# A two-layer graph network on 50,000 nodes: statistics of half the nodes in the edge pass, joint small operations in the update, one power for two units in the walk

## The chip, the core and the metric

The kernel runs on one NeuronCore of a Trainium2 chip. Its engines are TensorE (PE; its weight loads are listed as PEld), VectorE (DVE), ScalarE (ACT), GpSimd (POOL) and SyncE (SP), each with its own in-order stream of instructions; they wait for each other on semaphores. The metric is the device time of one execution in microseconds, the median of several runs.

## What is computed

Two layers over the same 50,000 nodes and 50,000 edges (`src`, `dst`, sorted by `dst`), each on a normalised and rectified copy of the node rows, with a residual:

```python
h = relu(layernorm(x))
pred = relu(h[src] @ W1 + b1) @ W2 + b2          # layer 0: 128 features
res  = x_child[dst] - pred                        # an index past the last child takes the last
agg  = segment_sum(res, src) / max(count(src), 1)
y    = h + agg @ Wu + bu
x    = x + (layernorm_core(y) * gamma + beta)
h   = relu(layernorm(x))                          # layer 1
msg = l2_normalize(concat(h[src], edge_attr))     # 128 + 64 features per edge
agg = segment_sum(msg, dst) / max(count(dst), 1)
x   = x + l2_normalize(agg @ W.T + b)
```

## The kernel before

Nodes are padded to 98 units of 512 rows (`G` = 4 tiles of 128). Most edges point at the last child, so layer 0 gathers child rows for a part of the edges only and counts the others.

- **Set-up** (to 127.4 us). Child rows are multiplied by `Wu` and written out as three bf16 parts, edge keys are prepared, `sum0` is zeroed by DMAs of ScalarE's queue. `row_terms` (9 rows by 512, fp32) holds the constant rows that a matmul adds to a unit's `y`: four copies each of the last child's row and of the bias row, each in its own block of 128 columns, and `bu`. SP fills it last, by the twelve DMAs of L501 to L506, and waits for them.
- **Layer 0** (127.4 to 640.8). 36 units of 512 edges in turns of four. POOL gathers child rows (L390) and scatter-adds the sums of each unit (L401); VectorE compares keys (`compare`, L854) one unit ahead of TensorE's sums (`sum_quad`, L371), ScalarE copies them (L382). SP loads the keys four units ahead (`load_keys`, L408). The first turn has extra work by its `opening(r)`, seven turns have `side(n, c)`: they rank the edges by destination for layer 1. At the end VectorE works out counts, their inverse (L979) and the plan of the walk, one dependent operation after another up to L1027; meanwhile `weight`, `has` and `far` are transposed and stored as tables (`last_weights`, `has_rows`, `far_rows`).
- **Update stage** (640.8 to 1440.2). One software-pipelined step per unit, in a loop of eight steps; a number such as `STATS_X` says how many units ahead of the last operation a part of the step works. VectorE's step in order: y from the sums and a PSUM bank (L1272, four operations), the reciprocals of three roots (L1264 twice, L1284), statistics of y (L337), z (L1294), x + beta (L1302), x1 (L1314), the shift (L1321), statistics of x1 and of x (L337: bn_stats; L345: bn_aggr), the message's last column (L1341). ScalarE: copies of transposes, squares, h (L1434), act (L1442), h1 (L1452), scaled messages (L1460), and three square roots at the end of the step (L1413). TensorE: transposes (L1353, L1361), norms (L1369), the row terms in fp32 (L1378), the MLP (L1381, L1383), h added to y by an fp32 product with the identity (L1386), messages (L1394), projection (L1401). POOL scatters the edge records into the order of the walk.
- **Walk** (1449.6 to 2308.6). For each unit of 512 sorted edges ScalarE's queue loads records (`rec_in`), POOL gathers node messages (L1541, four per unit, three units ahead), ScalarE copies the first nodes (L1675) and sums squares (L1682 to L1689, one unit ahead), POOL raises the squared lengths to -1/2 (L1549, 128 by 4), ScalarE scales the messages into a ring of 32 tiles (L1698). VectorE and TensorE go through 784 steps in groups of eight: fill the node numbers of a group (L1560, which waits for the messages that the group needs), one-hot matrices (L1574), one matmul (L1648) and one accumulation (L1584) per step. SP stores finished sums.
- **Output stage** (2311.3 to the end): edge part of the product, normalisation, residual, store.

Of the kernel before, what the change touches and what calls it, by code (L numbers as in the profile page):

```python
# [42 lines left out]
G = 4  # L43
# [32 lines left out]
TERMS = 2 * G + 1  # L76
# [88 lines left out]
def build(nc, x, src_cols, dst_cols, src_rows, dst_quads, dst_turned, edges, child_t, w1, b1, w2_t, b2, wu, bu,  # L165
          gamma, beta, wn_t, we_t, b, out):
    with ExitStack() as ctx:
# [28 lines left out]
        last_weights, has_rows = table("last_weights", TILES, P), table("has_rows", TILES, P)  # L196
# [19 lines left out]
        row_terms = sb("row_terms", [TERMS, UNIT])  # L216
# [23 lines left out]


# [98 lines left out]
        def norm_sums(dve, st, mv, u, bn_done, var_ready):  # L340

            dve.wait_ge(bn_done, u.r + 1)
            dve.nop(nofuse=True)
            for k in range(G):
                ins = nc.vector.bn_aggr(mv[:, u.c, k, :], st[:, u.c, k, :])  # L345
            ins.then_inc(var_ready, 1)
# [65 lines left out]
        with ExitStack() as phase:  # L412
# [4 lines left out]
            row_s = sb("row_s", [1, 2 * D], scope=phase)  # L417
# [12 lines left out]
            split_step, row_ready, row_copied, row_put = (sem("set_" + n) for n in (  # L430
                "split_step", "row_ready", "row_copied", "row_put"))
# [29 lines left out]
            def _(sp):  # L461
# [13 lines left out]
                sp.dma_start(we_s[EC:EC + 1, :], b.partition_broadcast(1)).then_inc(ld_small, 16)  # L475

# [22 lines left out]
                sp.wait_ge(row_copied, 1)  # L499
                sp.wait_ge(zero_set, 1)  # L500
                for k in range(G):  # L501
                    block_k = slice(k * D, (k + 1) * D)
                    sp.dma_start(row_terms[k:k + 1, block_k], row_s[:, 0:D]).then_inc(row_put, 16)
                    sp.dma_start(row_terms[G + k:G + k + 1, block_k],
                                 row_s[:, D:2 * D]).then_inc(row_put, 16)
                    sp.dma_start(row_terms[2 * G:TERMS, block_k],  # L506
                                 bu.partition_broadcast(1)).then_inc(row_put, 16)
# [3 lines left out]
                sp.wait_ge(ld_small, 16 * 3)  # L511
# [56 lines left out]
            def _(dve):  # L568
# [85 lines left out]
                chunks(dve, chunk)  # L654

# [71 lines left out]
        with ExitStack() as phase:  # L727
# [3 lines left out]
            def ob2(name, shape, dt=F32):  # L731
# [25 lines left out]
            keys = pb("keys", [P, 4, UNIT], I32)  # L757
            take, put = pb("take", [P, 4, G], I32), pb("put", [P, 4, G], I32)
# [7 lines left out]
            weight_out_s, has_out_s = pb("weight_out_s", [P, G, P]), pb("has_out_s", [P, G, P])  # L766
# [5 lines left out]
             weight_out) = (  # L772
# [3 lines left out]
                    "cnt_step", "weight_ready", "weight_turned", "weight_copied", "weight_out"))  # L776
# [5 lines left out]
            def _(sp):  # L782
# [6 lines left out]
                def opening(r):  # L789
                    if r == UNROLL - 1:  # L790
# [23 lines left out]
                for n, (t, rows) in enumerate(((last_weights[:, :], weight_out_s),  # L814
                                               (has_rows[:, :], has_out_s), (far_tiles, far_out_s))):
                    sp.wait_ge(weight_copied, n + 1)
                    for k in range(G):
                        sp.dma_start(t[k * WT:(k + 1) * WT, :], rows[0:WT, k, :]).then_inc(weight_out, 16)
                sp.wait_ge(weight_out, 16 * 3 * G)
# [17 lines left out]
            def _(dve):  # L837
# [72 lines left out]
                def side(n, c):  # L910
# [14 lines left out]
                    for q in range(*REST_PARTS[c]):  # L925
                        rest_hots(dve, turns, n * SIDE_REST + (q + FIRST_SIDE_REST - SIDE_REST), q % 2,
                                  rest_hot_p, rest_hot_t)

                nc.vector.memset(lo_t[:, 1, :, :], 0.0)
# [1004 lines left out]
```

## Time and profile before

| | us |
|---|---|
| timed runs | 2575.19, 2569.45, 2575.19 |
| their median | 2575.19 |
| the profiled execution's own time | 2578.0 |
| its span | 2576.3 |

| engine | busy us | share of the span |
|---|---|---|
| TensorE | 1971.4 | 77% |
| VectorE | 1819.4 | 71% |
| POOL | 1420.7 | 55% |
| ScalarE | 1334.5 | 52% |

The shares are means over stages with different limits, so the rows below go stage by stage. "Busy" is the union of an engine's instructions; instructions of one engine overlap in their pipeline, so the cost of one more is better read from start to next start than from its duration. What stands behind "<-" in an idle time is what ended it; "issue" means that the engine waited for nothing that the profile shows. PEclk is the clock granted to TensorE, 1.00 being 2.4 GHz and 0.50 being 1.2 GHz.

### The profile page before, as it was taken

To read this page: it belongs to the slowest core of one execution; us is meant where nothing else is said; L and a number is where in the kernel's file an instruction comes from. 1 tells how busy PE (TensorE), PEld (TensorE's weight loads), DVE (VectorE), ACT (ScalarE), POOL (GpSimd) and SP (SyncE) were. 2 spreads that over 40 slices of the span, in tenths; PEclk is the share of its full clock that TensorE was granted. 3 is DMA by queue.
4 is the path that set the end of the run, shared out by engine and by line. 5 is a ranking of instruction groups with operands and counts; after the bars stand their busy time and mean duration, and the time that the engine had idled before them with its cause. 6 is when DMAs were issued, how large, how long until landed. Compare 5 with 4: busy or idle time off the path is not lost. (4 is left out here: it accounts for less than half of the span.)

```text
span 2576.3 us, 54205 instructions
## 1 busy us (share of the span) xinstructions
PE 1971.4 (77%) x10387; PEld 1471.6 (57%) x10416; DVE 1819.4 (71%) x7596; ACT 1334.5 (52%) x4998; POOL 1420.7 (55%) x1409
## 2 busy tenths in 40 slices
PE   4437788882899999999998256676776667769998
PEld 3325555562577676667777234444444444449998
DVE  6586666657899999999999034555555555657888
ACT  1101222220598888888888355555543333108888
POOL 1088888886165555555556688888875543001111
PEclk8566666666899999999999556676666766775555
DMA  6844444445355555555554323344443433239998
GB/s 231 323 89 76 86 80 79 86 71 79 97 154 159 149 150 152 152 154 153 155 160 143 76 64 86 94 105 106 110 113 90 103 93 85 68 98 283 310 305 272
DMA packets 315046, 350.30 MB, mean 136 GB/s; under 512 B 85572, under 2 KB 228397, under 8 KB 313085
## 3 DMA queue, kind: packets, MB, share of 16 engines
q1 hardware_dynamic: 208045, 246.28, 31.7%
q0 software_dynamic: 52928, 63.19, 13.1%
q10 hardware_dynamic: 53904, 39.21, 5.0%
q14 instruction: 140, 1.15, 0.2%
q8 instruction: 29, 0.48, 0.1%
HBM read 191.37 MB, written 157.16 MB: 135 GB/s over the span
## 5 line engine op out<-in xcount | busy, mean ns | idle before, releaser
L1252 POOL DMA_INDIRECT rec<-up_edge_s,up_put x392 | 410.5, 1047 | 363.1 <-issue 264.5
L1541 POOL DMA_INDIRECT l_raw<-node_msg,l_raw x392 | 404.8, 1033 | 113.6 <-issue 102.6
L1698 ACT ACTIVATE l_msgs<-l_raw,l_inv_len 128x193 f32<-128x193 f32 x392 | 146.4, 445 | 402.3 <-POOL l_inv_len L1549 181.6
L1648 PE MATMUL ps_b<-l_msgs,l_hots 128*128 x392 | 175.0, 544 | 202.8 <-DVE l_sums L1584 202.3
L401 POOL DMA_INDIRECT sum<-l_combined,l_put x144 | 246.2, 1710 | 46.8 <-issue 44.6
L390 POOL DMA_INDIRECT l_taken<-child_proj,l_take x148 | 166.2, 1123 | 162.0 <-DVE l_take L844 117.2
L1648 PEld LDWEIGHTS ps_b<-l_msgs,l_hots 128*128 128x128 f32 x392 | 90.1, 283 | 280.1 <-issue 279.6
L1584 DVE SCALAR_TENSOR_TENSOR l_sums<-l_sums,keep,ps_b 128x194 f32 x196 | 81.7, 417 | 198.5 <-issue 118.7
L1648 PE MATMUL ps_a<-l_msgs,l_hots 128*128 x392 | 156.0, 495 | 72.9 <-DVE l_hots L1574 45.4
L371 PE MATMUL ps_sum<-l_taken,l_marks 128*128 128x128 bf16 x1080 | 112.2, 297 | 118.3 <-DMA l_taken<-child_proj,l_take 118.3
L1849 PE MATMUL ps_sum<-we_s,out_edge_t 65*128 65x128 f32 x784 | 187.4, 421 | 0.0
L1648 PE MATMUL ps_cnt<-l_msgs,l_hots 128*128 x392 | 157.4, 498 | 34.3 <-DVE l_sums L1584 30.2
L1849 PEld LDWEIGHTS ps_sum<-we_s,out_edge_t 65*128 65x128 f32 x784 | 179.2, 334 | 0.0
L1549 POOL TENSOR_TENSOR l_inv_len<-l_len,l_minus_half 128x4 f32<-128x4 f32 x98 | 107.9, 1101 | 127.5 <-ACT l_len L1689 114.4
L371 PEld LDWEIGHTS ps_sum<-l_taken,l_marks 128*128 128x128 bf16 x1080 | 104.6, 139 | 126.2 <-issue 115.8
L382 ACT COPY l_combined<-ps_sum 128x512 f32<-128x512 f32 x36 | 21.1, 585 | 274.7 <-PE ps_sum L371 232.2
L1434 ACT ACTIVATE up_y_s<-up_x_s,up_shift_x,up_rs_x 128x128 f32<-128x128 f32 x392 | 161.9, 493 | 0.0
L1648 PEld LDWEIGHTS ps_a<-l_msgs,l_hots 128*128 128x128 f32 x392 | 89.9, 276 | 112.8 <-issue 101.8
L1648 PE MATMUL ps_c<-l_msgs,l_hots 128*128 x392 | 149.3, 477 | 1.2
L1764 POOL TENSOR_TENSOR out_res_s<-out_res_s,kept 128x128 f32<-128x128 f32 x50 | 24.2, 484 | 226.2 <-ACT out_res_s L1872 226.2
L1648 PEld LDWEIGHTS ps_cnt<-l_msgs,l_hots 128*128 128x128 f32 x392 | 87.5, 270 | 88.0 <-issue 79.6
L1381 PE MATMUL ps_b<-up_ht_s,w_s 128*128 128x512 f32 x196 | 116.4, 677 | 27.1 <-ACT up_ht_s L1419 26.8
(286 smaller groups left out, 5533.9 us busy)
## 6 DMA issues: line engine op xcount, KB each, us to landing
sum<-l_sums SPq DMA_DIRECT2D x98, 388.0 KB
out_s_s<-sum SPq DMA_DIRECT2D x98, 388.0 KB, 4.7
node_msg<-up_msg_s SPq DMA_DIRECT2D x98, 258.0 KB, 2.7
sum<-zeros_big ACTq DMA_DIRECT2D x14, 1792.0 KB, 9.6
up_x_s<-in_x SPq DMA_DIRECT2D x98, 256.0 KB, 3.3
up_s_s<-sum SPq DMA_DIRECT2D x98, 256.0 KB, 3.0
out<-out_res_s SPq DMA_DIRECT2D x98, 256.0 KB, 3.6
up_edge_s<-in_edges SPq DMA_DIRECT2D x98, 132.0 KB, 3.3
```

The lines of the kernel that those rows point to most:

```text
L371: ins = nc.tensor.matmul(ps_sum[u.c2][:, to * D:(to + 1) * D], marks[:, u.c2, SQ[b] + to * P:SQ[b] + (to + 1) * P], rows[:, u.c, b, part * ...
L390: nc.gpsimd.indirect_dma_start(rows[:, u.c, k, :], None, source[:, :], bass.IndirectOffsetOnAxis(ap=take[:, u.c, k:k + 1], axis=0)).then_i ...
L401: nc.gpsimd.indirect_dma_start(target[:, :], bass.IndirectOffsetOnAxis(ap=put[:, u.c, k:k + 1], axis=0), combined[:, u.c2, k * D:(k + 1) * ...
L1252: nc.gpsimd.indirect_dma_start(rec[:, :], bass.IndirectOffsetOnAxis(ap=put[:, u.c4, k:k + 1], axis=0), edge_s[:, u.c4, k * RW:(k + 1) * RW ...
L1381: nc.tensor.matmul(ps_b[:, :], w1_s[:, :], ht_s[:, :], start=True, stop=False)
L1434: ins = nc.scalar.activation(y_s[:, u.c, cols], x_s[:, u.c, cols], ACT.Relu, bias=shift_x[:, u.c, k:k + 1], scale=rs_x[:, u.c, k:k + 1])
L1541: nc.gpsimd.indirect_dma_start(raw[:, u.c, k, 0:TW], None, node_msg[:, :], bass.IndirectOffsetOnAxis(ap=raw[:, u.c, k, TW + EC:TW + EC + 1 ...
L1549: nc.gpsimd.tensor_tensor(inv_len[:, u.c4, :], len2[:, u.c4, :], minus_half[:, :], ALU.pow).then_inc(inv_ready, 1)
L1584: nc.vector.scalar_tensor_tensor(out=at, in0=at, scalar=keep[:, bass.ds(k, 1)], in1=step_banks[c % 4][:, 0:MW], op0=ALU.mult, op1=ALU.add) ...
L1648: nc.tensor.matmul(step_banks[c % 4][:, 0:MW], hots[:, h % 2, c, :], msgs[:, bass.ds(slots[c], MW)], start=True, stop=True).then_inc(step_ ...
L1698: nc.scalar.activation(msgs[:, (u.c * G + k) * MW:(u.c * G + k) * MW + TW + EC], raw[:, u.c, k, 0:TW + EC], ACT.Copy, scale=inv_len[:, u.c ...
L1849: ins = nc.tensor.matmul(edge_banks[u.c2][:, k * D:(k + 1) * D], edge_t[:, u.c2, k * P:(k + 1) * P], we_s[:, :], start=True, stop=True)
```

## The change

- Set-up: the twelve DMAs into `row_terms` go. `bu` is loaded beside the two other constant rows, and VectorE splits the three rows into three bf16 parts (`row_parts`).
- Layer 0: in the first step of the first turn SP copies the parts into a bf16 `row_terms` of 51 rows with 60 DMAs. In the seven turns with side work SP loads x of the 49 even units, VectorE takes their statistics, ScalarE collects them. At the end ScalarE takes one root, and VectorE one reciprocal and one shift over all even units, ahead of the plan; VectorE also splits the weights into three bf16 parts, and one bf16 table (`term_rows`) takes the place of `last_weights` and `has_rows`.
- Update stage: statistics of x for odd units only; one root and one reciprocal per step in place of three of each; the row terms as one bf16 pass of 51 rows behind the transposes; h enters y by a transpose in place of the product with the identity; four loads of weights per unit in place of three.
- Walk: one power for two units, at odd steps; gathers four units ahead (three before), record loads six (five), casts and squares two (one).

The diff, cut to its core:

```diff
-TERMS = 2 * G + 1
+SPLIT = 3
+TERMS = SPLIT * (4 * G + 1)
+EVEN = UNITS // 2
+EVEN_SIDE = EVEN // SIDES
+EVEN_PARTS = ((0, 2), (2, 4), (4, 6), (6, 7))
...
-                for k in range(G):
-                    block_k = slice(k * D, (k + 1) * D)
-                    sp.dma_start(row_terms[k:k + 1, block_k], row_s[:, 0:D]).then_inc(row_put, 16)
...
-                sp.wait_ge(row_put, 16 * 3 * G)
...
+                for p in range(SPLIT):
+                    if p:
+                        dve.wait_ge(row_split, 2 * p - 1)
+                        nc.vector.tensor_tensor(row_s[:, :], row_s[:, :], row_parts[:, p - 1, :],
+                                                ALU.subtract).then_inc(row_split, 1)
+                        dve.wait_ge(row_split, 2 * p)
+                    nc.vector.tensor_copy(row_parts[:, p, :], row_s[:, :]).then_inc(row_split, 1)
...
                 def opening(r):
+                    if r == 0:
+                        for q in range(SPLIT):
+                            for k in range(G):
+                                block_k = slice(k * D, (k + 1) * D)
+                                for p in range(4):
+                                    row = q * 4 * G + k * 4 + p
...
+                                    sp.dma_start(row_terms[row:row + 1, block_k],
+                                                 row_parts[:, q, part]).then_inc(terms_in, 16)
...
+                    for j in range(*EVEN_PARTS[c]):
+                        sp.wait_ge(x_seen, n * EVEN_SIDE + (j + (1 if j < 4 else 0) - EVEN_SIDE))
+                        sp.dma_start(flat(x_s[:, j % 4, :, :]), group(x, n * (2 * EVEN_SIDE) + (2 * j - 2 * EVEN_SIDE))
+                                     ).then_inc(x_in[j % 4], 16)
...
+                        for k in range(G):
+                            ins = nc.vector.bn_stats(st_even[:, j % 2, k, :], x_s[:, j % 4, k, :])
+                        ins.then_inc(x_seen, 1)
...
+                            ins = nc.vector.bn_aggr(mv_turn[:, j, k, :], st_even[:, j % 2, k, :])
...
+                dve.wait_ge(even_root, 1)
+                nc.vector.reciprocal(rs_even[:, :], rs_even[:, :]).then_inc(even_inv, 1)
+                dve.wait_ge(even_inv, 1)
+                nc.vector.scalar_tensor_tensor(
+                    out=shift_even[:, :], in0=mv_even[:, :, :, 0].rearrange("p e k -> p (e k)"), scalar=-1.0,
+                    in1=rs_even[:, :], op0=ALU.mult, op1=ALU.mult)
+                dve.wait_ge(weight_copied, 1)
+                for p in range(SPLIT):
...
                 dve.wait_ge(row_step, 7)
                 dve.wait_ge(reached_in, 16)
...
-                        for n, t in enumerate((last_weights, has_rows)):
-                            sp.dma_start(weight_s[n * G:(n + 1) * G, u.c4, :],
-                                         t[bass.ds(u.r * G, G), :]).then_inc(w_in[u.c4], 16)
+                        for q in range(SPLIT):
+                            sp.dma_start(weight_s[q * 4 * G:(q + 1) * 4 * G, u.c4, :],
+                                         term_rows[bass.ds(u.r * (4 * G), 4 * G), :]).then_inc(w_in[u.c4], 16)
...
+                def invert(at):
...
+                        dve.wait_ge(roots, inverted(at))
+                        c = (at.c - 1) % WIDE
+                        nc.vector.reciprocal(rs[:, c, kinds, :], sd[:, c, kinds, :]).then_inc(inverses, 1)
...
-                    if u := at.ahead(STATS_X):
+                    if (u := at.ahead(STATS_X)) and u.c % 2:
                         dve.wait_ge(x_in[u.c], u.n * 16 + 16)
                         norm_stats(x_s[:, u.c, :], st_x, u, bn_x, dve)
...
-                        nc.tensor.matmul(proj_bank[u.c2][:, :], weight_s[:, u.c4, :], row_terms[:, :],
-                                         start=True, stop=False)
...
                             nc.tensor.matmul(proj_bank[u.c2][:, k * D:(k + 1) * D],
-                                             ht_s[:, k * P:(k + 1) * P], ident[:, :],
-                                             start=False, stop=False)
+                                             ht_s[:, k * P:(k + 1) * P], ident[:, :], is_transpose=True,
+                                             start=(k == 0), stop=False, skip_group_check=True)
+                        nc.tensor.matmul(proj_bank[u.c2][:, :], weight_s[:, u.c4, :], row_terms[:, :],
+                                         start=False, stop=False, skip_group_check=True)
...
+                    if kinds:
+                        nc.scalar.activation(sd[:, at.c, kinds, :], mv[:, at.c, kinds, :, 1], ACT.Sqrt,
+                                             bias=eps_col[:, 0:1]).then_inc(roots, 1)
...
-                    if u := at.ahead(3):
+                    if u := at.ahead(4):
                         if due(u.n):
                             pool.wait_ge(msg_ready, (u.r - 7) * G)
...
-                    if u := at.ahead(0):
+                    if (u := at.ahead(0)) and u.c % 2 and due(u.r):
                         pool.wait_ge(squared, u.r + 1)
                         pool.nop(nofuse=True)
-                        nc.gpsimd.tensor_tensor(inv_len[:, u.c4, :], len2[:, u.c4, :], minus_half[:, :],
-                                                ALU.pow).then_inc(inv_ready, 1)
+                        nc.gpsimd.tensor_tensor(
+                            inv_len[:, u.c4 - 1:u.c4 + 1, :].rearrange("p u k -> p (u k)"),
+                            len2[:, u.c4 - 1:u.c4 + 1, :].rearrange("p u k -> p (u k)"), minus_half[:, :],
+                            ALU.pow).then_inc(inv_ready, 1)
...
+                def pairs(u, d):
+                    return u.n * (WIDE // 2) + (u.c + d) // 2 + 1
...
-                    if u := at.ahead(5):
+                    if u := at.ahead(6):
...
-                    if u := at.ahead(1):
+                    if u := at.ahead(2):
...
-                            act.wait_ge(inv_ready, u.r - 3)
+                            act.wait_ge(inv_ready, pairs(u, -4))
...
-                        act.wait_ge(inv_ready, u.r + 1)
+                        act.wait_ge(inv_ready, pairs(u, 0))
```

## Rows read from the trace of the kernel before

**Rows 1.** Windows: length; busy PE, PEld, DVE, ACT, POOL; PEclk, DMA share, GB/s.

```profile
127.40:640.80 513.40, 357.19 (x2679) 252.04 (x2707) 356.67 (x1338) 95.21 (x165) 412.37 (x292) 0.66 0.45 80
640.80:1440.20 799.40, 748.45 (x4410) 557.59 (x4410) 723.32 (x4215) 655.35 (x1961) 435.93 (x490) 0.91 0.51 147
1449.60:2308.60 859.00, 556.04 (x1568) 364.87 (x1568) 456.35 (x1081) 343.61 (x1764) 514.19 (x495) 0.66 0.37 91
```

**Rows 2.** Groups by line, ScalarE, 750:1380: busy, mean ns | idle before, releaser.

```profile
L1413 ACT ACTIVATE up_sd<-up_mv,eps_col 128x4 f32<-128x4 f32 x81 | 24.1, 297 | 52.0 <-DVE up_mv L345 51.8 <-issue 0.3
```

**Rows 3.** Windows inside the update stage: its ramp, and its steady part.

```profile
690.00:695.00 5.00, 5.00 (x27) 4.39 (x25) 5.00 (x25) 2.96 (x9) 0.00 (x0) 0.66 0.13 28
...
750.00:1380.00 630.00, 604.30 (x3635) 451.00 (x3635) 593.30 (x3476) 536.81 (x1615) 359.16 (x405) 0.94 0.53 153
```

**Rows 4.** Groups by line, VectorE, 750:1380, same columns.

```profile
L337 DVE BATCH_NORM_STATS2 up_st_x<-up_x_s 128x6 f32<-128x128 f32 x324 | 67.7, 268 | 0.0
...
L1272 DVE SCALAR_TENSOR_TENSOR up_y_s<-up_s_s,inv_cnt,ps_c 128x128 f32<-128x128 f32 x164 | 46.0, 342 | 33.6 <-issue 32.1 <-PE ps_c L1401 1.0
```

**Rows 5.** Waits, 1455:1600, then 1600:1900: us, times, longest.

```profile
DVE l_nodes L1560 <- ACT l_msgs L1698: 69.7, 9, 29.7
...
DVE l_nodes L1560 <- ACT l_msgs L1698: 5.0, 2, 2.7
```

**Rows 6.** Waits, layer 0, 200:600, same columns.

```profile
DVE l_marks L854 <- PE ps_sum L371: 56.8, 16, 8.4
```

**Rows 7.** Timeline, SP's queue, end of set-up: start, duration.

```profile
124.64 0.43 SPq L506 DMA_DIRECT2D row_terms<-in_bu  x1
```

**Rows 8.** Windows at the end of set-up.

```profile
122.00:124.00 2.00, 0.00 (x0) 0.00 (x0) 0.00 (x0) 0.00 (x0) 0.00 (x0) 0.50 0.65 259
```

**Rows 9.** Timeline, VectorE, one update step: start, duration.

```profile
1068.48 0.14 DVE L1264 RECIPROCAL up_rs_x<-up_sd_x 128x4 f32<-128x4 f32 x1
1068.54 0.84 DVE L337 BATCH_NORM_STATS2 up_st_y<-up_y_s 128x6 f32<-128x128 f32 x4
...
1070.34 0.68 DVE L1302 TENSOR_TENSOR up_x_s<-up_x_s,beta_s 128x512 f32<-128x512 f32 x1
...
1072.00 0.15 DVE L1321 SCALAR_TENSOR_TENSOR up_shift_x<-up_mv_x,up_rs_x 128x4 f32<-128x4 f32 x1
1072.07 0.86 DVE L337 BATCH_NORM_STATS2 up_st<-kept 128x6 f32 x4
...
1073.13 0.83 DVE L337 BATCH_NORM_STATS2 up_st_x<-up_x_s 128x6 f32<-128x128 f32 x4
1073.89 0.35 DVE L345 BATCH_NORM_AGGREGATE up_mv<-up_st 128x2 f32<-128x6 f32 x4
1074.17 0.34 DVE L345 BATCH_NORM_AGGREGATE up_mv_x<-up_st_x 128x2 f32<-128x6 f32 x4
1074.43 0.12 DVE L1341 TENSOR_TENSOR up_msg_s<-up_len_s,up_rs 128x4 f32<-128x4 f32 x1
```

**Rows 10.** Timeline, VectorE, end of layer 0.

```profile
625.12 2.60 DVE L979 RECIPROCAL inv_cnt<-inv_cnt 128x392 f32<-128x392 f32 x1
```

**Rows 11.** Groups by line, TensorE, 750:1380.

```profile
L1386 PE MATMUL ps_c<-ident,up_ht_s 128*128 128x128 f32 x322 | 60.0, 343 | 0.0
...
L1353 PE MATMUL ps_a<-ident,up_y_s 128*128 128x128 f32 x324 | 48.6, 273 | 0.0
L1378 PE MATMUL ps_e<-row_terms,up_weight_s 9*128 9x512 f32 x81 | 45.5, 640 | 0.0
...
L1383 PE MATMUL ps_b<-up_far_s,one_row 1*128 1x512 bf16 x80 | 32.7, 408 | 0.0
```

**Rows 12.** Timeline, POOL, start of the walk: start, duration.

```profile
1454.67 1.01 POOL L1541 DMA_INDIRECT l_raw<-node_msg,l_raw  x1 [3.61 <-DMA l_raw<-rec]
...
1474.55 1.07 POOL L1549 TENSOR_TENSOR l_inv_len<-l_len,l_minus_half 128x4 f32<-128x4 f32 x1
...
1480.60 1.05 POOL L1549 TENSOR_TENSOR l_inv_len<-l_len,l_minus_half 128x4 f32<-128x4 f32 x1
```

More of the change, by code:

```diff
@@ L789, in opening @@
                 def opening(r):
+                    if r == 0:
[4 more added lines that the diff above has]
+                                    row = q * 4 * G + k * 4 + p
+                                    part = slice(0, D) if p < SPLIT else slice(D, 2 * D)
+                                    sp.dma_start(row_terms[row:row + 1, block_k],
+                                                 row_parts[:, q, part]).then_inc(terms_in, 16)
+                                row = SPLIT * 4 * G + q
+                                sp.dma_start(row_terms[row:row + 1, block_k],
+                                             row_parts[:, q, 2 * D:3 * D]).then_inc(terms_in, 16)
                     if r == UNROLL - 1:
@@ L968, in _ @@
                 nc.vector.tensor_tensor(rec_rows[:, :], start_f[:, :], row_i[:, 3, :], ALU.add).then_inc(row_step, 1)
+                for c in range(3):
+                    dve.wait_ge(keys_in[c], turns * 16 + 16)
                 dve.wait_ge(cnt_closed, 1)
@@ L1189, in x1_of, with inverted, odds, slot @@
                 return kept[:, bass.ds(u.place, 1), :].rearrange("p a f -> p (a f)") if u.stays else x1_s[:, u.d, :]
+            def inverted(at):
+                return 1 if isinstance(at.r, int) and at.r == 2 - STATS_X else at.r + STATS_X - 2
+            def odds(u):
+                return u.n * (WIDE // 2) + (u.c + 1) // 2
+            def slot(u, ahead):
+                return (u.c - ahead) % WIDE
+            def rooted(at):
+                units = at.ahead(STATS_1), at.ahead(Y), at.ahead(STATS_X)
+                kinds = [kind for kind, u in enumerate(units) if u and (kind != OF_X or u.c % 2)]
+                return slice(kinds[0], kinds[-1] + 1) if kinds else None
             def run(eng, step, lead):
@@ L1409, in _, with root @@
             def _(act):
-                def root(mv, sd, u, var_ready, root_ready):
-                    act.wait_ge(var_ready, u.r + 1)
-                    nc.scalar.activation(sd[:, u.c, :], mv[:, u.c, :, 1], ACT.Sqrt,
-                                         bias=eps_col[:, 0:1]).then_inc(root_ready, 1)
+                def root(at):
+                    kinds = rooted(at)
+                    for kind, ahead, ready in ((OF_1, STATS_1, var_1), (OF_Y, Y, var_y), (OF_X, STATS_X, var_x)):
+                        if (u := at.ahead(ahead)) and kinds and kinds.start <= kind < kinds.stop:
+                            act.wait_ge(ready, odds(u) if kind == OF_X else u.r + 1)
+                    if kinds:
+                        nc.scalar.activation(sd[:, at.c, kinds, :], mv[:, at.c, kinds, :, 1], ACT.Sqrt,
+                                             bias=eps_col[:, 0:1]).then_inc(roots, 1)
                 def step(at):
```

184 lines of the change are left out of this document (109 added, 75 removed).

## The prediction

> **What bounds the kernel now.** I read the stages first [rows 1]: layer 0 runs to 640.8 us, the update stage takes 799.4 us, the walk 859.0 us; the output stage behind them is not touched. The set-up ends where layer 0 begins.
>
> Then each stage's own limit. In the update stage I took the steady part, 750 to 1380 us, which holds 81 units (the count of any once-per-unit row [rows 2]), so 7.78 us per unit. VectorE is busy 593.30 of 630 us [rows 3], and its only idle time of size is 32.1 us of "issue" ahead of L1272 [rows 4], at the ends of the eight-unit loop: together 625 of 630. So VectorE sets the pace: 7.32 us of work and 0.46 us around it. TensorE is close behind (604.30, 7.46 per unit), ScalarE further (536.81, 6.63 per unit) [rows 3].
>
> The walk has two limits. From 1455 to 1600 us VectorE waits 69.7 us for messages (L1698); from 1600 to 1900 only 5.0 us for the same line [rows 5]. So the messages, and behind them POOL's gathers and powers, set the start; later the chain of the 784 sum steps does, and POOL only runs ahead.
>
> In layer 0 POOL's indirect DMAs set the pace (412.37 of 513.40 us [rows 1]) and VectorE has slack: it waits 56.8 us in 200 to 600 us ahead of its comparisons, L854, for TensorE alone [rows 6]. Only the plan at the end of the layer is a serial VectorE chain.
>
> **Set-up.** The twelve small DMAs into row_terms (L503 to L506), SP's last work, go. The last is issued at 124.64 us [rows 7], and layer 0 begins at 127.4. The zeroing of sum0 still moves 259 GB/s in 122 to 124 us [rows 8], so the block can't end much before 124.4: **-3 us**, between -4 and 0. The three-way split of the row terms adds five operations on one partition at the end of VectorE's stream, whose own work ends well before these DMAs; it costs nothing, and at most a microsecond if VectorE were last.
>
> **Layer 0.** SP gets 60 small DMAs in the first turn, between the keys of unit 4 and of unit 5. At the 0.43 us of the last old one [rows 7] they take 26 us. A unit takes about 14 us (513.40 us for 36), and keys are loaded four units ahead, so some 56 us cover them; beyond 0.9 us each they would show. VectorE gets the statistics of 49 even units: 0.76 us for four bn_stats and 0.26 for four bn_aggr, the pitches of the same operations in the update stage [rows 9], 50 us in all. The wait of 56.8 us [rows 6] covers them, since the comparison runs a unit ahead of the scatter that uses it. The 49 loads of 256 KB add 12.5 MB to a stage with 0.45 of its DMA share in use [rows 1]. I take **+1**, with 0 to +4 as bounds.
>
> The tail is different: new work stands on VectorE in front of the plan that ends the layer, queued in order. One reciprocal over 196 columns is half of L979's 2.60 us for 392 [rows 10], 1.3; the shift about 0.3; three copies and two subtractions of 512 columns at L1302's 0.68 [rows 9], 3.4. The wait for the turned weights (four transposes and a copy) passes behind the reciprocal and the shift. **+5**, between +3 and +8. The stores of the new table pass under the rest of the plan.
>
> **Update stage, VectorE.** For an even unit four bn_stats of x (0.76 from start to next start), four bn_aggr (0.26) and the shift (0.07) go, 1.09 us [rows 9]; for every unit two of three reciprocals go at 0.06 each (the second is like the row shown), 0.12. So an even step falls from 7.32 to 6.11 us of work, an odd one to 7.20, mean 6.66: 0.67 saved per unit. Of 98 units I count 93, five being ramp: **62 us at most**.
>
> **Update stage, the others.** ScalarE loses two of its three square roots of 0.297 us [rows 2] and is left with 6.03 us. TensorE loses two fp32 instructions of 640 ns (L1378) and about eight of 0.30 to 0.34 (L1386; the row of the other bank is alike), 1.28 + 1.3; it gains one bf16 pass of 512 columns like L1383, 0.41, and four transposes like L1353, 0.60 per unit [rows 11]. That leaves 7.46 - 2.58 + 1.01 = 5.9 us. So VectorE stays the bound, but in even steps by only 0.1 us over ScalarE. The joint root waits for the last of three sums, and the joint reciprocal stands behind L1272 of the next step, whose four operations cover the root. I take off 0.1 us for each of the 46 even steps: 62 - 5 = **-57**, between -40 (ScalarE and the hand-overs hold even steps at 6.6) and -66. SP's fourth small load per unit is no bound. The ramp: unit 0 needs no statistics of its own in this stage, two VectorE groups of 1.02 less with their hand-overs, **-2**, between -3 and 0.
>
> **Walk.** Gathers are 1.26 us apart, and the first power comes after 16 of them, 1454.67 to 1474.55 us; the next power 6.05 us later, four gathers and a power on [rows 12]. With the change the first power (units 0 and 1) comes after 24 gathers, 10 us later; unit 0's messages are 10 us late, unit 1's about 8 since ScalarE does them in order. Then a pair of units takes 8 x 1.26 and one power in place of 12.1. No row shows a power of eight columns. If it costs the 1.05 us of four columns [rows 12], a pair gains 1.05; if twice that, nothing. The messages bind until some 1650 us, about 15 pairs. So the walk ends between 10 - 16 = -6 and +10; halfway, 0.5 us gained per pair, it is **+2**, and I take that, since the rows are equally far from both ends. Loads and squares further ahead cost no instruction; ScalarE's casts and squares now wait for the power of the pair before, which is long done. Where the chain of sum steps binds, nothing changes.
>
> The row has 1.05 us for four columns [rows 12]. The Trainium skill's GPSIMD Engine Reference (section 3.1, Elementwise: side-by-side cycle accounting) gives about 2.6 cycles per element and core for a two-input operation, beside a fixed dispatch; by it four more columns would be nearly free, the walk would come to about -6 and the sum to some 8 us less. No run shows the eight columns yet.
>
> **Sum.** -3 + 1 + 5 - 57 - 2 + 2 = -54 us. The profiled execution took 2578.0 us (span 2576.3), 2.8 us over the median of the three runs, so 2524 in a profile like it and **2521 us** against the median of 2575.19.
>
> **Rivals.**
> A, forecast: VectorE keeps the bound, 2521.
> B, even steps gain little: ScalarE and TensorE hand each other ht_s, act_s and the banks within a step, and ScalarE already waits 51.8 us in 81 steps for VectorE's sums [rows 2]. If that ring takes 7.5 us per step, the stage gains 0.28 x 93 = 26 us instead of 57, which gives 2552. For it: ScalarE is within 0.1 us of VectorE. Against it: no wait of VectorE on TensorE of any size stands ahead of L1272 [rows 4].
> C, the statistics moved into layer 0 fall on its path. If VectorE's wait there only follows POOL's pace in another place, the 50 us come back in full and the time is 2571, no difference. Against it: they need neither POOL nor its queue, and the comparison is a unit ahead.
> D, slower: TensorE's clock. The granted clock is 0.91 in the update stage, where TensorE is busy 94% of the time, and 0.66 in layer 0 and in the walk, where it is busy 70% and 65% [rows 1]. With 5.9 us of 7.2 it would stand at 82%, between them. At 0.66 its 5.9 us (at the 0.94 of the steady part) become 8.4, 0.62 over today's step: +58 instead of -57, and 2636 in all. It eats into the gain below 0.77 and makes the kernel slower than today below 0.71 (5.9 x 0.94 / 7.78). Against it: at a lower clock TensorE is busier again, and in 690 to 695 us, at 0.66, both TensorE and VectorE were busy 5.00 of 5 us [rows 3], so VectorE was not starved there.
> The Trainium skill's page TensorE: Matmul & The Clock Gate (section HAM oscillation: how this bites in real kernels) says that gaps between groups of matmuls bring the clock down and that the cost of getting it back is paid each time; by that rule rival D is the outcome, 2636.
> E, the pairing doesn't do what it says: a power of eight columns costs two, and the late start stays, walk +10: 2529, inside the forecast's range.
>
> **How the numbers follow.** A with E 0.76 (range 2503 to 2540), B 0.11, C 0.05, D 0.08. The range leaves out C, D and a little of both ends: low is the bounds of the sum taken together but for some 3 us (-66 - 6 and the small terms), high takes in B: **2503 to 2556**. About 0.3%, 8 us, is what a measurement of this kernel can tell from no change. Faster by more: A and B, 0.87. Within: most of C, 0.05. Slower: D and the rest, 0.08.
>
> **What would show it.** Update stage: bn_stats of x half as many, VectorE's steps alternating near 6.1 and 7.2 us of work, "issue" ahead of L1272 still near 32 us, and the stage near 740 us. Rival B shows as waits of VectorE on TensorE at L1272 or on ScalarE's root; D as a granted clock under 0.77 there with VectorE under 90%. Layer 0 should grow by 5 to 7 us between its start and the update stage; tens of microseconds more there, with the waits ahead of L854 not shrinking, are C. In the walk the first power should start 30 us after the first gather, and its duration at eight columns decides E. The prediction is wrong above all if the update stage doesn't lose 40 us or more.

## The result, and the profile after

The changed kernel takes 2560.26 us (median of six runs) where the kernel before takes 2573.81 in runs beside it: a ratio of 0.9947, 95% interval 0.9932 to 0.9961. It is faster by 14 us, not by the 54 forecast, and 2560 lies above the range of 2503 to 2556. The profiled execution has a span of 2557.8 us against 2576.3, 18.5 less (that of before, 2578.0 us, lay 4 us above the median of its runs); the stages below add up to it.

| stage | before, us | after, us | difference | forecast |
|---|---|---|---|---|
| set-up | 127.4 | 123.0 | -4.4 | -3 |
| layer 0 | 513.5 | 522.5 | +9.0 | +6 |
| update stage | 808.7 | 773.9 | -34.8 | -59 |
| walk, to its last sum | 858.5 | 867.9 | +9.4 | +2 |
| rest | 268.1 | 270.5 | +2.4 | 0 |

A stage is counted here from its first computing instruction to that of the next, so the update stage holds some 9 us of ends that the window of [rows 1] leaves out.

Windows of the changed kernel: length; busy us of PE, PEld, DVE, ACT, POOL; granted clock, DMA share, GB/s. The first three answer to [rows 1], the last to the steady window of [rows 3].

```profile
123.00:645.50 522.50, 356.94 (x2679) 250.50 (x2707) 418.50 (x1737) 97.92 (x174) 411.78 (x292) 0.65 0.52 104
645.50:1419.40 773.90, 676.92 (x3920) 494.33 (x3920) 666.25 (x3583) 608.62 (x1769) 430.38 (x490) 0.89 0.53 153
1419.40:2287.30 867.90, 560.66 (x1568) 367.94 (x1568) 455.83 (x1080) 342.98 (x1764) 483.60 (x446) 0.66 0.37 90
720.00:1350.00 630.00, 574.93 (x3384) 418.16 (x3383) 572.91 (x3092) 522.16 (x1523) 372.17 (x422) 0.91 0.56 162
```

In the steady part VectorE's idle time has grown from 37 to 57 us in 630, though its work per unit fell, and the clock is 0.91 in place of 0.94. The groups by line of VectorE there (busy, mean ns | idle before, and what ended it) say where:

```profile
L1372 DVE SCALAR_TENSOR_TENSOR up_y_s<-up_s_s,inv_cnt,ps_c 128x128 f32<-128x128 f32 x172 | 48.2, 342 | 32.3 <-issue 25.8 <-PE ps_c L1495 5.1
L1372 DVE SCALAR_TENSOR_TENSOR up_y_s<-up_s_s,inv_cnt,ps_e 128x128 f32<-128x128 f32 x168 | 47.1, 342 | 15.2 <-PE ps_e L1495 13.8
...
L345 DVE BATCH_NORM_STATS2 up_st_x<-up_x_s 128x6 f32<-128x128 f32 x172 | 36.0, 270 | 0.0
...
L1436 DVE TENSOR_TENSOR up_msg_s<-up_len_s,up_rs 128x4 f32<-128x4 f32 x85 | 13.1, 155 | 8.2 <-ACT up_len_s L1571 7.4
```

The statistics of x are halved, as they should be, x172 for 85 units [rows 4]. The "issue" time is less, 25.8 us. New are 18.9 us ahead of L1372 for TensorE's L1495 (1.0 before [rows 4]), and 7.4 us ahead of L1436 for ScalarE's root of the norms. The joint root itself, ScalarE's groups:

```profile
L1511 ACT ACTIVATE up_sd<-up_mv,eps_col 128x12 f32<-128x12 f32 x43 | 13.1, 304 | 29.9 <-DVE up_mv L353 29.8
L1511 ACT ACTIVATE up_sd<-up_mv,eps_col 128x8 f32<-128x8 f32 x42 | 12.8, 304 | 29.3 <-DVE up_mv L353 28.2
```

Its operation costs hardly more at 8 or 12 columns (304 ns) than one of the three did at 4 (297 [rows 2]).

### The profile page after: what moved, and what is told of

Read it like the earlier page. It is cut to its first block and busy times, and to the rows that moved or that the text cites. A ratio compares the mean times of both kernels' runs of the same rounds, so it can differ in the third digit from the quotient of the medians.

```text
span 2557.8 us, 53480 instructions
## 1 busy us (share of the span) xinstructions
PE 1903.5 (74%) x9897; PEld 1408.5 (55%) x9926; DVE 1823.6 (71%) x7368; ACT 1288.4 (50%) x4815; POOL 1383.3 (54%) x1360
## 5 line engine op out<-in xcount | busy, mean ns | idle before, releaser
L1639 POOL DMA_INDIRECT l_raw<-node_msg,l_raw x392 | 397.6, 1014 | 234.5 <-issue 214.5
L1488 PE MATMUL ps_sum<-wn_s,up_h1t_s 128*128 128x128 f32 x784 | 135.2, 325 | 9.4 <-ACT up_h1t_s L1524 9.4
L1488 PEld LDWEIGHTS ps_sum<-wn_s,up_h1t_s 128*128 128x128 f32 x784 | 114.3, 224 | 34.4 <-issue 34.4
```

What stands on the lines that cost most here:

```text
L1488: ins = nc.tensor.matmul(msg_bank[u.c2][:, k * D:(k + 1) * D], h1t_s[:, u.c2, k * P:(k + 1) * P], wn_s[:, :], start=True, stop=True)
L1639: nc.gpsimd.indirect_dma_start(raw[:, u.c, k, 0:TW], None, node_msg[:, :], bass.IndirectOffsetOnAxis(ap=raw[:, u.c, k, TW + EC:TW + EC + 1 ...
```

## Experiments

Times in one profile are compared stage by stage; ratios are to the kernel before, run on the same chip. Each starts from the changed kernel or, where that is said, from another experiment, and the diff is against that. The update stage varies even where its code is the same: 773.9 us in the changed kernel, 777.2 and 785.9 in two runs that alter only the walk (experiment 4), 778.8 in one that alters only layer 0 (experiment 5). So a difference of less than some 12 us between two profiles shows nothing about this stage by itself.

**1. The wait at the end of a step.** A stretch of the changed kernel behind its last loop, where the steps stand one after another in the program ("straight" below), VectorE and then ScalarE (start, duration):

```profile
1321.69 0.34 DVE L353 BATCH_NORM_AGGREGATE up_mv<-up_st_x 128x2 f32<-128x6 f32 x4
...
1321.99 1.11 DVE L1372 SCALAR_TENSOR_TENSOR up_y_s<-up_s_s,inv_cnt,ps_c 128x128 f32<-128x128 f32 x4
...
1327.83 0.34 DVE L353 BATCH_NORM_AGGREGATE up_mv<-up_st 128x2 f32<-128x6 f32 x4
1328.38 0.17 DVE L1436 TENSOR_TENSOR up_msg_s<-up_len_s,up_rs 128x4 f32<-128x4 f32 x1 [0.21 <-ACT up_len_s L1571]
1328.49 1.12 DVE L1372 SCALAR_TENSOR_TENSOR up_y_s<-up_s_s,inv_cnt,ps_e 128x128 f32<-128x128 f32 x4
```

```profile
1322.14 0.30 ACT L1511 ACTIVATE up_sd<-up_mv,eps_col 128x12 f32<-128x12 f32 x1 [0.79 <-DVE up_mv L353]
...
1328.06 0.19 ACT L1571 ACTIVATE up_len_s<-ps_cnt 128x4 f32<-128x4 f32 x1
```

An even step runs from 1321.99 to 1328.49, 6.50 us. ScalarE cannot start it before VectorE's last sums of x at 1321.69 (its joint root waits for them), works without a gap to 1328.06, and only there computes the norms that VectorE's last operation, L1436, waits for until 1328.38. The even step is as long as ScalarE's; the others of this stretch take 6.49 to 6.55 us.

ScalarE's root of the norms moved up, behind the copy of h1's transpose:

```diff
                         nc.scalar.copy(h1t_s[:, u.c2, :], tr1_bank[:, :]).then_inc(h1t_ready, 1)
+                    if u := at.ahead(0):
...
+                        nc.scalar.activation(len_s[:, u.c2, :], n2_bank[:, u.c2 * G:(u.c2 + 1) * G],
+                                             ACT.Sqrt).then_inc(len_ready, 1)
...
-                    if u := at.ahead(0):
...
-                        nc.scalar.activation(len_s[:, u.c2, :], n2_bank[:, u.c2 * G:(u.c2 + 1) * G],
-                                             ACT.Sqrt).then_inc(len_ready, 1)
                     root(at)
```

> The changed kernel with one thing moved: ScalarE takes the root of the message norms (len_s) right behind the copy of the transposed h1, not at the end of its step. Ring theory: VectorE's last operation of a step waits for that root, which stands near the end of ScalarE's step, and ScalarE's step itself cannot begin before VectorE's last sums of the step before (the joint root waits for all three); so an even step lasts as long as ScalarE's 6.1 us and the hand-overs, 6.49 instead of 6.1. Then even steps in the straight part fall to about 6.2, the 7.4 us of waits of VectorE for that root in 630 us go, and the update stage (773.9 us) loses 10 to 16 us. Clock theory alone (TensorE's slow step behind the loop's end is what ate the gain): even steps of the straight part stay at 6.5 and the stage moves by less than 4 us.

Measured: 2546.08 us, ratio 0.9872 (0.9855 to 0.9890, against 0.9947 for the changed kernel); update stage 758.7 us, 15 less. A second run with this early root (experiment 4) has 762.3, so both lie under the four of 773.9 to 785.9 without it. VectorE in the same run:

```profile
1324.42 1.12 DVE L1372 SCALAR_TENSOR_TENSOR up_y_s<-up_s_s,inv_cnt,ps_c 128x128 f32<-128x128 f32 x4
...
1330.58 0.12 DVE L1436 TENSOR_TENSOR up_msg_s<-up_len_s,up_rs 128x4 f32<-128x4 f32 x1
1330.63 1.10 DVE L1372 SCALAR_TENSOR_TENSOR up_y_s<-up_s_s,inv_cnt,ps_e 128x128 f32<-128x128 f32 x4
```

The even step is 6.21 us, and no wait stands ahead of L1436. The ring theory holds for this part. The clock theory isn't refuted: 10.7 and 8.7 us of waits for TensorE ahead of L1372 remain in the 630 us of that run.

**2. TensorE's clock.** The waits for TensorE come in single long steps. Four of the eight loops have one behind the loop's end (8.0 to 8.8 us), and five more (8.2 to 8.6 us) stand elsewhere. One behind a loop's end, in the changed kernel: VectorE's loop ends, TensorE, VectorE, and the windows of the two steps.

```profile
1060.23 1.16 PE L1495 MATMUL ps_c<-neg_wc_s,up_act_s 128*128 128x128 f32 x8
...
1073.65 2.05 PE L1473 MATMUL ps_b<-up_ht_s,w_s 128*128 128x512 f32 x2 [3.36 <-ACT up_ht_s L1517]
...
1079.61 1.92 PE L1495 MATMUL ps_c<-neg_wc_s,up_act_s 128*128 128x128 f32 x8
```

```profile
1066.24 1.12 DVE L1372 SCALAR_TENSOR_TENSOR up_y_s<-up_s_s,inv_cnt,ps_c 128x128 f32<-128x128 f32 x4 [3.52 <-issue]
...
1081.76 1.12 DVE L1372 SCALAR_TENSOR_TENSOR up_y_s<-up_s_s,inv_cnt,ps_c 128x128 f32<-128x128 f32 x4 [1.61 <-PE ps_c L1495]
```

```profile
1066.30:1073.00 6.70, 3.68 (x32) 3.39 (x30) 6.47 (x34) 3.09 (x13) 2.87 (x5) 0.87 0.36 119
1073.00:1081.80 8.80, 8.15 (x28) 5.47 (x29) 7.19 (x41) 6.25 (x19) 3.82 (x5) 0.51 0.60 174
```

VectorE issues nothing for 3.52 us at the end of its loop, ScalarE's root waits for the sums behind it, and TensorE for ScalarE's copy: it is idle for 3.36 us. Behind that gap the granted clock is 0.51, so at its lower level of 1.2 GHz nearly throughout; the projection L1495 takes 1.92 us in place of 1.16, and VectorE waits 1.61 us for it. The step lasts 8.81 us, where an odd one takes 7.1. The Trainium skill's page TensorE: Matmul & The Clock Gate (HAM oscillation: how this bites in real kernels) says that a wait between groups of matmuls, if it is long enough, lowers the clock and that the cost is paid each time; these rows agree, with 3.36 us idle and 0.51 behind it.

```diff
+                    if at.c == 1 and due(at.r):
+                        for _ in range(10):
+                            nc.tensor.matmul(ps_b[:, 0:D], ident[:, :], wn_s[:, :], start=True, stop=True)
                     if u := at.ahead(MLP):
                         pe.wait_ge(w_in[u.c4], u.n4 * 64 + 64)
```

> The changed kernel with ten small matmuls (identity by wn, into ps_b before it is rewritten) put into TensorE's step behind the loop's end, where it idles 3.4 us for ScalarE. They add nothing to the result. Clock theory: the granted clock no longer falls to 0.51 in the step behind, its instructions don't double, the one step in eight of 8.3 to 8.8 us falls to about 7.2, the clock of the steady part rises from 0.91 to 0.95 or more, and the update stage loses 8 to 12 us. Ring theory alone: that step stays above 8, and the stage is the same or, by the added matmuls, up to 5 us longer.

Measured: 2563.48 us, ratio 0.9932 (0.9911 to 0.9954), no gain; stage 778.0.

```profile
720.00:1350.00 630.00, 591.91 (x3598) 440.13 (x3596) 573.39 (x3082) 522.34 (x1520) 366.02 (x420) 0.92 0.56 162
```

Neither expectation fits. The step behind the loop's end took 7.2 to 7.4 us in all eight loops, but eight steps of 8.2 to 8.5 stand elsewhere, where there were five, and the clock stayed at 0.92. So the gap at the loop's end isn't the only place where the clock falls. A guess is that TensorE, with less work, waits in every step. The next run fills every step, on top of the early root:

```diff
+                    if (u := at.ahead(MLP)) and due(u.r):
+                        for _ in range(3):
+                            nc.tensor.matmul(ps_b[:, 0:D], ident[:, :], wn_s[:, :], start=True, stop=True)
```

> The early root of the norms, and three small matmuls (identity by wn into ps_b before it is rewritten; they add nothing to the result) in every step ahead of TensorE's wait for ht, about 0.9 us per step. Clock theory: busier, TensorE keeps its clock; the granted clock of the steady part goes from 0.92 to 0.94 or more, the steps above 8 us vanish, and the stage falls from 758.7 to about 748. If instead the clock falls whatever fills that gap, the added work only lengthens TensorE's slow steps: stage 765 or more.

```profile
720.00:1350.00 630.00, 602.86 (x4015) 466.99 (x4014) 588.63 (x3194) 540.01 (x1574) 384.81 (x439) 0.95 0.58 167
```

Measured: 2537.06 us, ratio 0.9855 (0.9836 to 0.9874); stage 752.5 against 758.7 with the early root alone, which is within the variation of the stage, and the two ratios overlap. What the run does show is the clock, 0.95 against 0.92, and where the long steps are: only behind the loop's end, 8.0 to 8.8 us in all eight loops. The expectation that they vanish was wrong there.

**3. What the statistics were worth.** All statistics of x back in the update stage:

```diff
-                return u.n * (WIDE // 2) + (u.c + 1) // 2
+                return u.r + 1
...
-                    if (u := at.ahead(ROOT_X)) and u.c % 2:
+                    if u := at.ahead(ROOT_X):
...
-                    if (u := at.ahead(STATS_X)) and u.c % 2:
+                    if u := at.ahead(STATS_X):
```

> The changed kernel with the statistics of x taken for all units in the update stage (joint root and reciprocal stay; the statistics of layer 0 are still taken but not used). By VectorE's work alone, as the sum had it, every even step gets 1.09 us back: +50 us, stage 824. Ring theory: even steps only go from 6.49 to the 7.1 of the odd ones, 0.62 x 46 = +28 us, stage about 802.

Measured: 2595.46 us, ratio 1.0075 (1.0059 to 1.0091); stage 814.7, 41 us more than the changed kernel's, between the two expectations.

```profile
720.00:1350.00 630.00, 571.65 (x3206) 417.59 (x3205) 585.12 (x3285) 497.75 (x1444) 346.35 (x397) 0.87 0.53 152
```

The comparison with the kernel before asks for more. This run has the same statistics there, fewer small operations on VectorE and ScalarE, and less work on TensorE (busy 571.65 us against 604.30 [rows 3], with the row terms behind the transposes), and yet its stage is no shorter: 814.7 against 808.7. The 6 us are within the variation, and the two differ in more than TensorE's work, so this alone names no cause. The granted clock is 0.87, against 0.94 [rows 3]. Filled as above:

> The run with all statistics in the update stage (814.7 us, 6 us longer than before the change although it has less work on three engines), with three small matmuls per step ahead of TensorE's wait for ht. Clock theory: what made it longer than before is the clock, 0.87 against 0.94, since TensorE was given less work; filled up, the clock is 0.94 or more again, the steps of 8.1 to 8.6 us inside the loop vanish but for the one behind its end, and the stage falls to 795 to 800, under the 808.7 of before. If TensorE's work and clock don't matter here, it stays at 812 or more.

```profile
720.00:1350.00 630.00, 588.61 (x3725) 441.18 (x3724) 590.12 (x3320) 498.44 (x1459) 349.54 (x403) 0.94 0.54 155
```

Measured: ratio 1.0047 (1.0032 to 1.0062), stage 804.6: 10 us back, clock 0.94, between the two expectations; the step behind the loop's end stayed at 7.8 to 8.5 us. Work added to TensorE went with a shorter stage, as the clock theory has it. But 10 us are within the variation of the stage, and the two ratios touch; the test that stands clear of both is experiment 6.

**4. The walk.** POOL in the changed kernel, and VectorE's waits for messages in its first 75 us (in all, times, longest): the first power comes 29.9 us after the first gather, against 19.9 [rows 12], and the second 11.7 us later. The last line has the waits of the kernel before in its own first 75 us.

```profile
1424.55 1.01 POOL L1639 DMA_INDIRECT l_raw<-node_msg,l_raw  x1 [3.64 <-DMA l_raw<-rec]
...
1454.48 1.69 POOL L1647 TENSOR_TENSOR l_inv_len<-l_len,l_minus_half 128x8 f32<-128x8 f32 x1
...
1466.15 1.68 POOL L1647 TENSOR_TENSOR l_inv_len<-l_len,l_minus_half 128x8 f32<-128x8 f32 x1
```

```profile
DVE l_nodes L1660 <- ACT l_msgs L1801: 54.6, 4, 37.8
...
DVE l_nodes L1560 <- ACT l_msgs L1698: 48.8, 4, 29.7
```

The walk of before in the changed kernel:

```diff
-                    if u := at.ahead(4):
+                    if u := at.ahead(3):
...
-                    if (u := at.ahead(0)) and u.c % 2 and due(u.r):
+                    if u := at.ahead(0):
...
-                    if u := at.ahead(6):
+                    if u := at.ahead(5):
...
-                    if u := at.ahead(2):
+                    if u := at.ahead(1):
```

> The changed kernel with the walk of the kernel before (one power per unit, gathers three units ahead, loads five, squares one). If the walk's 9.8 us come from the later first messages, the first sum comes 36.6 us after the start of the walk as before instead of 44.7, the walk falls from 871.5 to about 862 us, and the total to about 2551. If they come from elsewhere (memory traffic, the place of the tables), the walk stays near 870 and the total near 2560.

```profile
1428.55 0.64 DVE L1686 TENSOR_SCALAR l_same<-keep 128x784 f32<-128x784 f32 x1 [10.28 <-PEq L1226]
...
1465.24 0.42 DVE L1682 SCALAR_TENSOR_TENSOR l_sums<-l_sums,keep,ps_a 128x194 f32 x1 [1.30 <-PE ps_a L1746]
```

Measured: the first sum comes 36.7 us after the start of the walk, and from that start to the end the kernel is 8.0 us shorter than the changed one (1130.4 us for walk and rest, against 1138.4). The total stayed at 2562.73, ratio 0.9943 (0.9922 to 0.9965), because layer 0 took 528.6 us in the profiled run and the update stage 777.2, with the same code. Whether those are chance was the question of the next run, the same walk with the early root.

> The early root of the norms together with the walk of the kernel before. If the 7.9 us that the walk of before gave in the run with it alone are real and only covered by the scatter of layer 0 in that run (528.6 us there, 522.5 in the changed kernel), this is 8 us under the run with the early root alone: ratio to the kernel before near 0.984, about 2538 us. If they are given back in layer 0 whenever that walk is in the program, the ratio stays at 0.987.

Measured: 2535.42 us, ratio 0.9837 (0.9820 to 0.9854), some 9 us under the early root alone (0.9872). The two intervals just don't overlap, and walk and rest are again 7 us shorter (1129.7 against 1136.9), so the gain is the walk's. And the power for two units with the old leads:

```diff
-                    if u := at.ahead(4):
+                    if u := at.ahead(3):
...
-                    if u := at.ahead(6):
+                    if u := at.ahead(5):
...
-                    if u := at.ahead(2):
+                    if u := at.ahead(1):
```

> The changed kernel with the power for two units, but gathers three, loads five, squares one unit ahead as before. First power after 20 gathers instead of 24. If the late start of the walk is the gathers queued ahead of the first power, half of it goes: the first sum comes 39 to 40 us after the start of the walk (36.6 before, 44.7 changed). If the pairing in ScalarE's order makes it, it stays near 44.

```profile
1435.77 1.01 POOL L1639 DMA_INDIRECT l_raw<-node_msg,l_raw  x1 [3.65 <-DMA l_raw<-rec]
...
1460.68 1.69 POOL L1647 TENSOR_TENSOR l_inv_len<-l_len,l_minus_half 128x8 f32<-128x8 f32 x1
```

Measured: 2566.84 us, one run, with the longest update stage of all that have its code (785.9). First power 24.9 us after the first gather, first sum 39.6 us after the start of the walk, as expected: each four gathers queued ahead of the first power put it off by 5 us, four by the pairing and four by the longer lead.

**5. Layer 0.** The changed kernel without the loads of x and the statistics of even units, so that it normalises their rows by constants:

```diff
-                    for j in range(*EVEN_PARTS[c]):
...
-                        for k in range(G):
-                            ins = nc.vector.bn_stats(st_even[:, j % 2, k, :], x_s[:, j % 4, k, :])
...
+                nc.vector.memset(mv_turn[:, :, :, :], 1.0).then_inc(even_var, 1)
```

> The changed kernel without the loads of x and the statistics of even units in layer 0 (constants stand in their place, so the rows of even units are normalised by wrong numbers; all else stays). If the statistics cost the 4 to 6 us by which the turns of layer 0 grew, layer 0 falls from 522.4 to about 517, with its tail as it is (4.3 us of it). If the growth comes from the 60 small DMAs at the start, it stays at 521 to 522.

Measured: 2554.59 us, one run; layer 0 516.9 us. Its last scatter is issued 504.1 us into the stage, as before the change (504.0), against 509.7 in the changed kernel and 507.9 to 515.9 in the nine other runs that keep the statistics. So the growth goes with the loads and statistics and not with the 60 small DMAs, as far as one run can tell. But it is not all the statistics' own time. At the twelfth of the 144 scatters, ahead of the first statistics (74.6 us), the changed kernel is at 62.2 us already, where the kernel before is at 58.9, this run at 58.8, and the nine others at 61.2 to 66.1. What the trace has there, in the changed kernel and then in this run:

```profile
134.65 7.57 POOL L398 DMA_INDIRECT l_taken<-child_proj,l_take  x1 [0.30 <-issue]
134.79 6.67 DVE L907 TENSOR_TENSOR_SCAN order_scratch<-order_no_counts,order_scratch 49x3136 f32<-49x3136 f32 x1
...
135.22 6.67 DVE L903 TENSOR_TENSOR_SCAN order_scratch<-order_no_counts,order_scratch 49x3136 f32<-49x3136 f32 x1
136.84 6.51 POOL L409 DMA_INDIRECT sum<-l_combined,l_put  x1 [1.62 <-issue]
```

A scan of VectorE stands beside the last gather ahead of the first scatter in the one, and beside that scatter in the other; the operation beside it is the slow one. Whether this makes the later start is not shown. In the changed kernel VectorE's waits ahead of its comparisons in 200 to 600 us are down to 23.6 us, from 86.0 (the first line is that of the kernel before, and goes with the 56.8 us of [rows 6]):

```profile
DVE l_marks L854 <- DMA sum<-l_combined,l_put: 29.2, 9, 3.5
...
DVE l_marks L888 <- PE ps_sum L379: 22.7, 10, 8.6
...
DVE l_marks L888 <- DMA sum<-l_combined,l_put: 0.9, 3, 0.4
```

**6. Together.** The early root, the walk of before, three matmuls in every step and ten behind the loop's end:

```diff
+                    if (u := at.ahead(MLP)) and due(u.r):
+                        for _ in range(10 if at.c == 1 and due(at.r) else 3):
+                            nc.tensor.matmul(ps_b[:, 0:D], ident[:, :], wn_s[:, :], start=True, stop=True)
```

> What the runs so far point to, put together: the changed kernel with the early root of the norms, the walk of before, three small matmuls in every step of TensorE ahead of its wait for ht and ten in the step behind the loop's end. If the clock makes the one step of 8.1 to 8.8 us that is left per loop, it falls to 7.2, the stage goes from 752.5 (three matmuls alone) to about 742, and the whole to about 2520 (ratio 0.978). If that step comes from the loop's end itself, the stage stays near 752 and the whole near 2529.

The steady part, and below it VectorE's waits, first in the same kernel without the added matmuls (the second run of experiment 4), then in this one:

```profile
720.00:1350.00 630.00, 561.22 (x3477) 420.60 (x3477) 583.09 (x3169) 534.87 (x1564) 376.09 (x431) 0.93 0.57 165
...
720.00:1350.00 630.00, 603.83 (x4229) 475.08 (x4228) 598.63 (x3248) 545.76 (x1603) 389.72 (x447) 1.00 0.59 170
```

```profile
DVE up_y_s L1372 <- PE ps_c L1495: 10.3, 8, 1.6
DVE up_y_s L1372 <- PE ps_e L1495: 8.3, 9, 2.3
...
DVE up_y_s L1372 <- issue: 26.0, 9, 3.5
...
DVE up_y_s L1372 <- PE ps_e L1498: 0.7, 3, 0.3
```

Measured: 2520.04 us, ratio 0.9775 (0.9761 to 0.9788), the fastest version and as the first of the two expectations had it; stage 740.9 us, clock 1.00, and of VectorE's waits only the 26.0 us at the loop's end are of any size. The same kernel without the added matmuls has ratio 0.9837 (0.9820 to 0.9854), a stage of 762.3 us and a clock of 0.93. All eight steps behind its loop's end take 8.1 to 8.8 us; here they take 7.2 to 7.3, and no other step of the steady part is over 7.5 but those that hold the loop's end. Only matmuls that nobody reads were added, and the waits of 18.6 us for TensorE fell to 1.0: the clock is worth 21 us. The kernel before, in which VectorE hardly waits for TensorE, was not run with added matmuls, so what they would give there stays open.

## Why the prediction was wrong, point by point

- **Set-up, -3**: right in size, -4.4, just past its bound of -4.
- **End of layer 0, +5**: right. The chain from the long reciprocal to the start of its last operation took 18.5 us instead of 14.2, +4.3; the stage gets 3.2 of it, since the update now starts closer behind the chain:

```profile
626.51 2.60 DVE L1033 RECIPROCAL inv_cnt<-inv_cnt 128x392 f32<-128x392 f32 x1
...
629.90 1.37 DVE L1039 RECIPROCAL rs_even<-rs_even 128x196 f32<-128x196 f32 x1
...
634.16 0.44 DVE L1051 CAST l_keys<-l_keys 98x512 bf16<-98x512 f32 x1
```

  The reciprocal of 196 columns took 1.37 us (1.3 forecast), the split 2.7 us (3.4).
- **Turns of layer 0, +1 (0 to +4)**: too small. 5.7 us in the profiled run, 4 to 12 in the others. The 60 DMAs took 39 us instead of 26 (0.43 us was the cheapest of the twelve old ones, which took up to 1.47), still inside the 56 that cover them. The step that failed is "the wait of 56.8 us covers them", in part: VectorE's waits ahead of the comparisons did shrink by 62 us, so they took most of the work. But of the 5.7 us 2 to 3 stand there before the first statistics, for which the sum had no term, and at which units the rest comes through isn't shown. So rival C is shown only as far as the run without loads and statistics goes, at no more than a tenth to a quarter of its price.
- **VectorE in the update stage, 62 us at most**: the prices were right. In the straight part odd steps take 7.1 us (7.20 forecast), even ones 6.14 to 6.2 once nothing holds them (6.11). With both holds gone (experiment 6) the stage was 740.9 us, 9 below the forecast of 749.7.
- **The other engines, 5 us taken off**: the step that failed, and the main one. It let VectorE keep the bound with 0.1 us off for each even step; the stage gained 34.8 us, not 59. Two terms were missing: a wait for ScalarE, told here, and TensorE's clock, told next. I followed the joint root to the reciprocal behind L1272 and found it covered; I did not look at L1436 ahead of L1272, which waits for an operation near the end of ScalarE's step. That is rival B's ring, at 15 us (experiment 1), smaller than the 31 it was given. A slip without effect: the eight instructions "of 0.30 to 0.34" of TensorE come to 2.6 us one after another; the 1.3 is what they keep the engine busy, since they overlap.
- **TensorE's clock**: rival D had the mechanism and the wrong form. I priced one clock for the whole stage with a threshold at 0.77, and the mean only went to 0.91. But it falls for some microseconds at a time, one step then lasts over 8 us, and the others can't make that good. That took about 21 us (experiment 6). TensorE was left with 6.8 us busy per unit (574.93 for 85 units), not with 5.9. The waits at L1372 (L1272 before) that the prediction named as a sign of rival B were this. The row used against it, 690 to 695 us with VectorE busy throughout [rows 3], lies in the ramp, where VectorE had work in hand.
- **The walk, +2**: late by 8.1 us at the first sum, near the 8 to 10 worked out, and a power of eight columns took 1.69 us, near the halfway value. What failed is "the messages bind until some 1650 us, about 15 pairs". The first 48 sums regained 1 us; behind them the sums ran at their own pace, and all 784 took 823.3 us from first to last against 821.9. The 69.7 us of waits [rows 5] held 29.7 of waiting for the very first messages, which I counted as a stage bound by messages. The 2.6 cycles per element of the Trainium skill's GPSIMD Engine Reference (section 3.1), which the page measured on an addition, don't carry over to this power: four more columns, nearly free by the page, cost 0.64 us.

The two misses of the update stage (15 and 21 us, each known to a few us only) are more than the 24 by which it missed, since the forecast held 9 us of slack in it; the walk adds 7, layer 0 adds 3 in the profiled run and more in the others.

What stays open: why the growth of layer 0's turns differs by 8 us between runs of the same code and why it begins ahead of the statistics, and which of the waits in a step starts each fall of the clock.

## What to carry to other kernels

Before trusting a gain on the busiest engine, list for the shortened step every wait of that engine on work near the end of another engine's step; a loop of two engines runs at the slower one plus the hand-overs, and moving one small operation can open it. Making TensorE's share smaller isn't free where it feeds a tight loop: a mean clock hides single steps at half speed, and a little useless matmul work in the gaps can pay (21 us here, in the kernel whose other hold was gone). Running further ahead costs at the start what stands in the queue ahead of the first result; it is regained only while that queue is the bound.

## What was not expected of the hardware

Less work for TensorE came with a lower granted clock (0.94 before, 0.91 in the changed kernel, 0.87 with all statistics back), and matmuls that nobody reads, 0.9 us per step and ten behind each loop's end, made the stage shorter (740.9 against 762.3 us, clock 1.00 against 0.93). ScalarE's root costs nearly the same at 4 and at 12 columns (297 and 304 ns), while POOL's power goes from 1.05 to 1.69 us from 4 to 8.
